# Strassen's seven products in the first FFN product of a transformer layer, with its output through DRAM

### What does this kernel compute?

```python
def _L0_attn_ref(hidden_states, Wq, bq, Wk, bk, Wv, bv, Wo):   # x: (4, 4096, 2048); 16 heads, 4 KV heads, D = 128
    q = hidden_states @ Wq.T + bq
    k = hidden_states @ Wk.T + bk
    v = hidden_states @ Wv.T + bv
    ...
    sq = elu_plus_one(q)
    sk = elu_plus_one(k)
    kv = jnp.einsum('bhsd,bhse->bhde', sk, v)
    qkv = jnp.einsum('bhsd,bhde->bhse', sq, kv)
    k_sum = sk.sum(axis=2)
    norm = jnp.einsum('bhsd,bhd->bhs', sq, k_sum)
    attn = qkv / (norm[..., None] + EPS)
    ...
    return attn @ Wo.T

def absmean_quant(w):
    scale = jnp.mean(jnp.abs(w))
    mask = (jnp.abs(w) >= scale * 0.7).astype(w.dtype)
    return jnp.sign(w) * mask

def _L0_ffn_ref(x, w1, b1, w2, b2):                            # w1: (8192, 2048), w2: (2048, 8192)
    w1_q = absmean_quant(w1)
    w2_q = absmean_quant(w2)
    h = jnp.einsum('bsd,fd->bsf', x, w1_q) + b1
    h = jax.nn.gelu(h, approximate=False)
    out = jnp.einsum('bsf,df->bsd', h, w2_q) + b2
    return out

x = _layernorm(x + _L0_attn_ref(x, ...), axis=-1)
x = _layernorm(x + _L0_ffn_ref(x, ...), axis=-1)
```

### What was edited?

The first product runs once over all 2048 tokens. Its work is cut into 64 quads `u`: a pair of hidden chunks (`j`) times a pair of 512-token blocks (`P`). Four quads are computed as before, with 64 matmuls each; 60 use Strassen's seven products of half the inner length (8 matmuls each). GpSimd makes five sums of weight blocks for each `j`. The sums of token blocks are made at the start, six into buffers of their own, four in place. ScalarE copies three products out of PSUM; VectorE and GpSimd combine the seven. Gelu's output goes to DRAM (`hd`) and is loaded again for the second product, which still runs in two passes of 1024 tokens. Ternary w1 and the transposed tokens are no longer stored and loaded again. Fewer of the 128 weight tiles are summed during attention, more beside the first product.

```diff
-NW_KV = 32
-NW_Q = 40
-NW_WO = 24
+NW_KV = 22
+NW_Q = 32
+NW_WO = 14
...
+NU = 64
+NU_CL = 4
+THR2_QUAD = 58
...
+    hd = nc.dram_tensor("hd", [2, 2, 128, 64 * 512], BF16, kind="Internal").ap()
...
+    def w_half_block(fc, hf):
+        return w1q_sb(fc)[:, hf * 1024:(hf + 1) * 1024]
+    def w_sum(j, i):
+        o = (j % 2) * 5120 + i * 1024
+        return rw8[:, o:o + 1024]
+    def xblk(P, hf, th):
+        o = (2 * P + th) * 8192 + hf * 4096
+        return r3[:, o:o + 4096]
+    def xsum(P, i):
+        o = (P * 3 + i) * 4096
+        return r1[:, o:o + 4096]
...
+    def tq(u, i):
+        o = 2560 + ((u % 2) * 4 + i) * 512
+        return rwf[:, o:o + 512]
...
+        load_w2(4)
+        e.wait_ge(d_hs[2], n_hs(31))
+        e.wait_ge(d_hs[3], n_hs(31))
+        load_hid(0, 0, 60, 64, d_ha[3])
+        e.wait_ge(v_q, n_q(63, VC12))
+        e.wait_ge(p_c, n_pc(63))
+        e.wait_ge(a_h, n_h(63, H22))
+        e.wait_ge(d_hs[1], n_hs(31))
+        for i in range(4):
+            load_w2(5 + i)
+            load_hid(0, 1, 16 * i, 16 * i + 16, d_hb[i])
...
+        e.wait_ge(t_z, 28)
+        load_hid(1, 0, 0, 12, d_ha[0])
...
+        def sum_block(j, i):
+            a11, a12 = w_half_block(2 * j, 0), w_half_block(2 * j, 1)
+            a21, a22 = w_half_block(2 * j + 1, 0), w_half_block(2 * j + 1, 1)
+            if i == Q5:
+                e.wait_ge(v_w1, 2 * j + 1)
+                if j >= 4:
+                    e.wait_ge(t_m, n_m(2 * (j - 2) + 1, M3))
+                e.tensor_tensor(w_sum(j, 0), a11, a12, ALU.add, saturate=False).then_inc(p_q)
+            else:
+                if i == Q1:
+                    e.wait_ge(v_w1, 2 * j + 2)
+                x, y, op, k = {Q1: (a11, a22, ALU.add, 1), Q6: (a21, a11, ALU.subtract, 2),
+                               Q7: (a12, a22, ALU.subtract, 3), Q2: (a21, a22, ALU.add, 4)}[i]
+                e.tensor_tensor(w_sum(j, k), x, y, op, saturate=False).then_inc(p_q)
+        def last_sums(u):
+            e.wait_ge(v_q, n_q(u, VC12))
+            e.tensor_tensor(tq(u, 3), tq(u, 3), tq(u, 2), ALU.add).then_inc(p_c)
+            e.wait_ge(p_c, n_pc(u) - 1)
+            e.tensor_tensor(tq(u, 3), tq(u, 3), tq(u, 1), ALU.subtract).then_inc(p_c)
+        for i in (Q5, Q1, Q6, Q7, Q2):
+            sum_block(2, i)
+        for u in range(NU_CL, NU):
+            j, P = u // 2, u % 2
+            if u > NU_CL:
+                last_sums(u - 1)
+            if j + 1 < 32:
+                for i in (Q5,) if P == 0 else (Q1, Q6, Q7, Q2):
+                    sum_block(j + 1, i)
+        last_sums(NU - 1)
...
+            for o, (th, par) in enumerate(((0, 0), (0, 1), (1, 0), (1, 1))):
...
+                for dc in range(16):
+                    ins = e.matmul(PB[CL_BANK[u][o]], w1q_sb(2 * j + par)[:, dc * 128:(dc + 1) * 128],
+                                   xblk(P, dc // 8, th)[:, (dc % 8) * 512:(dc % 8 + 1) * 512],
+                                   start=(dc == 0), stop=(dc == 15))
+                ins.then_inc(t_cl)
...
+        def product(u, i, w, x):
+            for dc in range(8):
+                ins = e.matmul(PB[m_bank(u, i)], w[:, dc * 128:(dc + 1) * 128], x[:, dc * 512:(dc + 1) * 512],
+                               start=(dc == 0), stop=(dc == 7))
+            ins.then_inc(t_m)
...
+            if P == 0:
+                e.wait_ge(p_q, n_qs(j, Q1))
+            if u < NU_CL + 2:
+                e.wait_ge(v_bs, 2 * P + 2)
+            if first:
+                e.wait_ge(a_h, 12)
+            elif u >= NU_CL + 2:
+                e.wait_ge(v_q, n_q(u - 2, VC12))
+            product(u, M1, w_sum(j, 1), xsum(P, 0))
+            if u < NU_CL + 2:
+                e.wait_ge(v_bs, 4 + 2 * P + 2)
+            if not first:
+                e.wait_ge(a_c, n_c(u - 1, C1))
+            product(u, M4, w_half_block(2 * j + 1, 1), xblk(P, 1, 0))
...
+            product(u, M5, w_sum(j, 0), xblk(P, 1, 1))
...
+            product(u, M6, w_sum(j, 2), xsum(P, 1))
...
+            product(u, M7, w_sum(j, 3), xsum(P, 2))
...
+            product(u, M2, w_sum(j, 4), xblk(P, 0, 0))
...
+            product(u, M3, w_half_block(2 * j, 0), xblk(P, 0, 1))
...
-                for t in range(2):
-                    for dc in range(16):
-                        ins = e.matmul(PB[F1_BANK[k % 4][t]], w1q_sb(k)[:, dc * 128:(dc + 1) * 128],
-                                       x1T(s, t, dc), start=(dc == 0), stop=(dc == 15))
...
+            elif q == 0:
+                e.wait_ge(a_abs, NW_ALL)
             elif q == W2_PRE:
-                e.wait_ge(t_h, 128)
+                e.wait_ge(t_m, n_m(62, M3))
...
+        e.wait_ge(a_x1T, 16)
+        e.tensor_tensor(xsum(0, 0), xblk(0, 0, 0), xblk(0, 1, 1), ALU.add).then_inc(v_bs)
+        e.tensor_tensor(xsum(0, 2), xblk(0, 1, 0), xblk(0, 1, 1), ALU.add).then_inc(v_bs)
+        e.wait_ge(a_x1T, 32)
+        e.tensor_tensor(xsum(1, 0), xblk(1, 0, 0), xblk(1, 1, 1), ALU.add).then_inc(v_bs)
...
+        tern_w1(4)
+        tern_w1(5)
+        e.wait_ge(v_bs, 4)
+        for P in range(2):
+            e.wait_ge(t_cl, 12 + 4 * P)
+            e.wait_ge(p_bs, P + 1)
+            e.tensor_tensor(xblk(P, 0, 1), xblk(P, 0, 1), xblk(P, 1, 1), ALU.subtract).then_inc(v_bs)
+            e.tensor_tensor(xblk(P, 1, 0), xblk(P, 1, 0), xblk(P, 0, 0), ALU.subtract).then_inc(v_bs)
+        def sum_c12(u):
+            e.wait_ge(t_m, n_m(u, M3))
+            e.tensor_tensor(tq(u, 2), PB[m_bank(u, M3)], tq(u, 2), ALU.add).then_inc(v_q)
+        for u in range(NU_CL, NU):
+            j, P = u // 2, u % 2
+            if u > NU_CL:
+                sum_c12(u - 1)
+            if u == THR2_QUAD:
                 make_threshold(1)
-        for q in range(W2_PRE):
+            if j + 1 < 32:
+                tern_w1(2 * (j + 1) + P)
+            elif u == NU - 1:
+                tern_w2(0, 0)
+            e.wait_ge(a_c, n_c(u, C5))
+            if u >= NU_CL + 2:
+                e.wait_ge(a_h, n_h(u - 2, H22))
+            e.tensor_tensor(tq(u, 3), tq(u, 1), tq(u, 2), ALU.subtract).then_inc(v_q)
+            e.wait_ge(v_q, n_q(u, VD))
+            e.tensor_tensor(tq(u, 0), tq(u, 0), tq(u, 3), ALU.add).then_inc(v_q)
+            e.wait_ge(t_m, n_m(u, M6))
+            e.wait_ge(v_q, n_q(u, VG))
+            e.tensor_tensor(tq(u, 3), PB[m_bank(u, M6)], tq(u, 0), ALU.add).then_inc(v_q)
+            e.wait_ge(t_m, n_m(u, M7))
+            e.wait_ge(v_q, n_q(u, VH))
+            e.tensor_tensor(tq(u, 0), PB[m_bank(u, M7)], tq(u, 0), ALU.add).then_inc(v_q)
+            e.wait_ge(t_m, n_m(u, M2))
+            e.tensor_tensor(tq(u, 1), PB[m_bank(u, M2)], tq(u, 1), ALU.add).then_inc(v_q)
+        sum_c12(NU - 1)
+        for q in range(1, W2_PRE):
...
+        def store_hid(u, half):
+            j, P = u // 2, u % 2
+            e.wait_ge(a_h, n_h(u, H21 if half == 0 else H22))
+            e.dma_start(out=hd[P, half, :, 2 * j * 512:(2 * j + 2) * 512],
+                        in_=hb_half(P, half)).then_inc(d_hs[2 * P + half], 16)
+        def gelu(u, half, par, src):
...
+            e.activation(hb(P, half, par), src, AF.Gelu,
+                         bias=b1_sb[:, 2 * j + par:2 * j + par + 1]).then_inc(a_h)
...
+        def copy_product(u, i, k, slot):
+            e.wait_ge(t_m, n_m(u, i))
...
+            e.activation(tq(u, slot), PB[m_bank(u, i)], AF.Copy).then_inc(a_c)
+        for u in range(NU_CL, NU):
+            halves = list(w_behind_u(u))
+            if u > NU_CL:
+                e.wait_ge(v_q, n_q(u - 1, VC12))
+                gelu(u - 1, 1, 0, tq(u - 1, 2))
+            copy_product(u, M1, C1, 0)
+            if u > NU_CL:
+                store_hid(u - 1, 0)
+            for h in halves[:1]:
+                abs_half(h)
+            copy_product(u, M4, C4, 1)
+            copy_product(u, M5, C5, 2)
+            if u > NU_CL:
+                e.wait_ge(p_c, n_pc(u - 1))
+                gelu(u - 1, 1, 1, tq(u - 1, 3))
+            for h in halves[1:]:
+                abs_half(h)
+            if u > NU_CL:
+                store_hid(u - 1, 1)
+            e.wait_ge(v_q, n_q(u, VF))
+            gelu(u, 0, 0, tq(u, 0))
+            e.wait_ge(v_q, n_q(u, VC21))
+            gelu(u, 0, 1, tq(u, 1))
```

More of the change, by code:

```diff
@@ L25, with w_behind_u @@
 W_KV0 = 6
-NW_KV = 32
-NW_Q = 40
-NW_WO = 24
+NW_KV = 22
+NW_Q = 32
+NW_WO = 14
 NW_ATT = NW_KV + NW_Q
 NW_FULL = NW_ATT + NW_WO
-NW_ALL = NW_FULL + 2 * (128 - NW_FULL)
-NW_HALF = NW_ALL - NW_FULL
+NW_HALF = 2 * (128 - NW_FULL)
+NW_ALL = NW_FULL + NW_HALF
 NW_COL2 = NW_ALL - 64
+NU = 64
+NU_CL = 4
+THR2_QUAD = 58
 def w_behind_kv(sc):
[L38 to L41, removed]
+    a = sc - W_KV0
+    return range(a, a + 1) if 0 <= a < NW_KV else range(0)
 def w_behind_q(n):
-    a = NW_KV + n // 2 + (n + 1) // 8
-    return range(a, NW_KV + (n + 1) // 2 + (n + 2) // 8)
+    return range(NW_KV + n // 2, NW_KV + (n + 1) // 2)
 def w_behind_wo(i):
[L50 to L58, removed]
+    a = NW_ATT + i // 3
```

(248 more changed lines are left out.)

129 lines of the change are left out of this document (32 added, 97 removed).

### Where does the old version spend its time?

The page is one execution under the profiler, slowest core; times in us unless marked ns, Lnnn a source line. Parts: engine busy times, 40 slices in busy tenths (PEclk is TensorE's granted clock), DMA queues, the critical chain, the costliest instruction groups (busy, mean ns, idle before and its releaser), DMA issues.

```text
span 2574.9 us, 30380 instructions; the slowest of 8 cores (2560.1 to 2574.9 us)
## 1 busy us (share of the span) xinstructions
PE 2505.6 (97%) x11780; PEld 1141.1 (44%) x11780; DVE 891.3 (35%) x907; ACT 620.6 (24%) x887; POOL 275.9 (11%) x333
## 2 busy tenths in 40 slices
PE   4999999999999999999999999999999999999998
PEld 1444444444444444444444444444444444444443
DVE  1222344444565555545774757020000000000021
ACT  0234677753323444412000000021221210000000
POOL 3000000003442000000221112010000000000000
PEclk9999999999999999999999999999999999999999
DMA  9995787797769999956885858255112110312253
GB/s 163 223 227 178 239 237 222 200 275 275 265 251 294 325 313 301 299 165 209 290 272 178 277 191 262 100 188 168 41 37 103 39 31 24 108 63 69 82 188 114
DMA packets 97949, 481.75 MB, mean 187 GB/s; under 512 B 12432, under 2 KB 12432, under 8 KB 59280
## 3 DMA queue, kind: packets, MB, share of 16 engines
q1 hardware_dynamic: 54432, 310.97, 37.1%
q0 software_dynamic: 33008, 145.77, 19.8%
q10 hardware_dynamic: 10368, 23.07, 3.4%
HBM read 431.53 MB, written 85.98 MB: 201 GB/s over the span
## 4 chain that ended last, share of the span: by engine, by line
PE 91%; DMA 5%; issue 1%; DVE 1%; ACT 1%; POOL 1%; DVEq 0%; POOLq 0%; ACTq 0%; SPq 0%
PE PB L657 34%; PE PB L679 30%; PE PB L577 8%; PE PB L614 6%; PE PB L693 4%; PE PB L541 3%; PE PB L551 3%; DMA RW<-wvh 1%; DMA MA<-w1h 1%; DMA MA<-w2h 1%; DMA R<-xres 1%; DMA x1s<-R 1%; ACT MA L918 1%; PE PB L564 0%; PE PB L566 0%
## 5 line engine op out<-in xcount | busy, mean ns | idle before, releaser
L679 PE MATMUL PB<-R 128*128 128x512 fp8e4 x2688 | 582.6, 379 | 0.0
L657 PE MATMUL PB<-R,MC 128*128 128x512 bf16 x2048 | 446.0, 381 | 3.6 <-ACT R L974 3.6
L679 PEld LDWEIGHTS PB<-R 128*128 128x128 bf16 x2688 | 263.4, 98 | 317.0 <-issue 0.5
L863 DVE TENSOR_TENSOR MC<-PB,MC 128x512 f32<-128x512 f32 x56 | 38.4, 685 | 824.1 <-PE PB L679 714.6
L657 PEld LDWEIGHTS PB<-R,MC 128*128 128x128 fp8e4 x2048 | 201.0, 98 | 247.3 <-issue 8.6
L1016 ACT ACTIVATE R<-PB,b_sb 128x512 bf16<-128x512 f32 x192 | 131.5, 686 | 456.5 <-PE PB L657 456.4
L577 PE MATMUL PB<-R,MB 128*128 128x512 bf16 x1024 | 235.3, 384 | 0.0
L657 PE MATMUL PB<-MA,MC 128*128 128x512 bf16 x1024 | 231.5, 379 | 0.0
L657 PE MATMUL PB<-MB,MC 128*128 128x512 bf16 x1024 | 231.5, 379 | 0.0
L779 DVE TENSOR_SCALAR MB<-MA,thr 128x2048 fp8e4<-128x2048 f32 x107 | 140.9, 1316 | 221.2 <-PE PB L657 130.2
L679 PE MATMUL PB<-R,RW 128*128 128x512 fp8e4 x800 | 174.9, 379 | 0.0
(11 more groups left out here) (112 smaller groups left out, 1763.3 us busy)
## 6 DMA issues: line engine op xcount, KB each, us to landing
MA<-w1h SPq DMA_DIRECT2D x128, 1024.0 KB, 7.2
MA<-w2h SPq DMA_DIRECT2D x65, 1024.0 KB, 8.0
MB<-w2h SPq DMA_DIRECT2D x64, 512.0 KB, 10.4
MB<-w2h SPq DMA_DIRECT2D x31, 1024.0 KB, 8.1
R<-xb POOLq DMA_DIRECT2D x32, 512.0 KB, 76.2
x1s<-R POOLq DMA_DIRECT2D x16, 1024.0 KB, 5.7
w1qd<-MC POOLq DMA_DIRECT2D x64, 256.0 KB, 7.5
MC<-w1qd SPq DMA_DIRECT2D x64, 256.0 KB, 2.6
```

The costliest lines, as they stand in the source:

```text
L657: ins = e.matmul(PB[F1_BANK[k % 4][t]], w1q_sb(k)[:, dc * 128:(dc + 1) * 128], x1T(s, t, dc), start=(dc == 0), stop=(dc == 15))
L679: ins = e.matmul(PB[F2_BANK[P][cc]], hid(fc)[:, c * 128:(c + 1) * 128], w2q_sb(s, g, q)[:, j * 512:(j + 1) * 512], start=(fc == 0), stop=( ...
L863: e.tensor_tensor(zt(i), PB[F2_BANK[c // 4][c % 4]], zt(i), ALU.add).then_inc(v_z)
```

### How long did it take before?

| | before |
|---|---|
| device time, median | 2588.54 us (2587.99 to 2899.27) |
| the profiled execution's own time | 2576.57 us |
| span of the profile (slowest core) | 2574.9 us |
| TensorE matmul busy | 2505.6 us (97%) |
| VectorE busy | 891.3 us (35%) |
| ScalarE busy | 620.6 us (24%) |
| GpSimd busy | 275.9 us (11%) |
| moved by DMA | 481.75 MB, mean 187 GB/s |

### What was expected?

The prediction took TensorE to bound the kernel at the first FFN product: 2588.5 us, less 103 for matmuls, plus 30 for reading hidden values back, less 3 for fewer weight sums in attention, gives 2513 us, range 2482 to 2555 us.

### Faster or slower?

Change in run time: +0.44%.

The changed kernel takes 2593.51 us (median of 18 runs; before 2587.29 us beside it). Its ratio to the kernel before is 1.0044, interval 1.0024 to 1.0063: slightly slower, within 2%, where 2513 us was forecast. In some executions of either kernel the cores of one die run slower; the medians hold these executions too, and the ratio leaves them out.

The account below looks back on a forecast made before the run.

Parts of the forecast that it names:

- The arithmetic: First FFN product: 60 of 64 quads fall from 64 matmuls to 56, saving 480 matmuls, 103 us, all on the path.
- The chain of sums should hide: Strassen quads: the other engines' sums and copies fit behind TensorE's 12.0 us, each bank having about eight products' time.
- VectorE's 7.8 us of work per quad: Strassen quads: one ternary tile (1.32 + 2.35 us) and six 512-column operations at about 0.69 us, some 7.8 us.
- The way to slower that was named: GpSimd's fp8 sums beside busy VectorE take twice as long, adding 230 us, near 2740 us; slower by over 2%: 0.08.
- The start of the second product: Reading hidden values back beside w2 and stores takes about 85 us where TensorE needs them after 51; 30 us counted.
- 4 us less ahead of the FFN (3 were forecast): Attention stages, ahead of the FFN: fewer weight sums there give back perhaps 3 us.

### Why was the prediction wrong?

**The arithmetic was right.** Seven products of eight matmuls instead of 64 in each of 60 quads save 480 matmuls, 103 us. TensorE's matmul time did fall by 81 us; the other 22 went into matmuls that took longer, at a mean granted clock of 0.981 where it was 0.993. With the loads of half tiles moved ahead of the w1 tile, the 60 quads took 729 us, where 60 times 56 matmuls of 0.216 us make 726.

**"The chain of sums should hide" failed.** This step added each engine's durations, saw VectorE at 7.8 us and ScalarE at 7 us of a 12 us quad, and called the rest slack. It did not follow who waits for whom around the loop, nor two engines at once. Its reason, that each PSUM bank has about eight products before it is needed again, did not hold either: TensorE waited 18.9 us for ScalarE's copies out of PSUM, and 30.6 us for GpSimd's weight sums, which the step had counted as busy time only. The main cause of the measured outcome is this: the quads took 801 us instead of 729, 72 us, because a ring closed over them. SyncE issues the half tiles of w2 only after VectorE's ternary of the same quad; ScalarE, in order, waits for such a tile (286 us in all) with its copies and Gelus behind it; VectorE's combination waits for the copies (112 us), and the next ternary follows the combination. That is 25.6 us per two quads in 28 of 57 spans of the trace, and 26.7 on average, against TensorE's 24.2. Moving those loads one place forward won 68 us and took nothing out of the computation.

**Durations were taken from engines that worked alone.** VectorE's 7.8 us of work per quad became 11.4: with GpSimd busy beside it, the ternary's second operation took 3.13 us instead of 2.35, and a sum of 512 columns from SBUF took 1.7 to 2.0 us instead of 0.69. With GpSimd's sums cut to 64 columns, the rest left out, both came back (2.352 and 0.692 us) and the quads took 734 us. So late loads and long operations were each necessary; removing either freed TensorE. VectorE's sums that read PSUM and one SBUF buffer stayed at 0.69 us throughout. The Trainium skill's page "SBUF — State Buffer", section "Who interferes with whom", says that a VectorE instruction with two SBUF inputs contends with a GpSimd instruction that reads SBUF, and one with at most one SBUF input outside the two-port modes does not. The trace agrees, with these 2.0 and 0.69 us. A ternary's first operation, with one SBUF tensor as input, grew too, from 1.28 us beside the short sums to 1.69; why is not shown.

**The way to slower that was named was near, and its size was off.** It had GpSimd's fp8 sums take twice as long as assumed, 31.6 us per two quads; that doubled the f32 sums as well, and the fp8 sums alone would have made 27.1. They took 2.26 us, just the time assumed; it was the f32 sums of 512 columns that took 2.3 and 3.0 us instead of 1.13, and GpSimd worked 21.9 us per two quads where 15.8 were counted. Its own work was not the limit: with the loads moved it was as busy, 545 of 600 us, and TensorE waited for none of its sums. How much it cost through VectorE, and how much through its own sums coming late, is not shown.

**The start of the second product was mis-sized: 49 us, not 30.** (The 27.7 MB counted there take 89 us at the 311 GB/s assumed, not 85.) The cause forecast was present: hidden values, w2 and stores fill the DMA engines (321 GB/s at a share of 0.98), and TensorE waits 35.5 us for ternary w2. The term left out is the clock: it was granted at 0.78 and 0.94 in the two 60 us windows in which TensorE stood still for 23.6 and 11.9 us. Their 84.5 us of busy time hold 329 matmuls, where 0.216 us each would make 391; the 62 missing are the other 13 to 14 us. A different order of the loads won 8 us, hardly beyond the noise; 9.4 MB less of hidden loads won 20 us and left 17.3 us of wait. So the bytes are a large part; what is behind the rest is not settled.

**A term was missing: the second pass.** The first product of the second token half used to stand between the two second products, 442 us in which the layer norm of the first half ran unseen. Without it, VectorE reaches the next evictions only after the eight chunks of that layer norm, the last of them 10 to 13 us apart, each waiting for its load, and TensorE waits 17.9 us near 2220 us, at a clock of 0.83. Interleaving the two won 19 us.

**The sum as it came out**, on core 4 of both kernels: 4 us less ahead of the FFN (3 were forecast), 39 us less in the first product, 70 us more in the second; 28 us more between their spans, 13 between the slowest cores, 0.44% or 11 us by the ratio. With half tiles ahead of w1 tiles, the other order of loads and the interleaved layer norm together the kernel took 0.9671 of the time before, 2489 us on that chip: a gain of the size forecast was there, but not in the change as it stood.

### What carries over to other kernels?

When an operation is cut on the busiest engine, do not add up the others engine by engine: walk once around the loop from each wait to what releases it, transfers included, and compare the length of that ring with the new, shorter period. Put loads that one engine needs ahead of loads that wait for another engine in the same in-order queue. And ask what the removed stage was hiding: a block of 442 us of TensorE work covers a layer norm and its transfers that nobody had to schedule.

### What did the runs show of the hardware?

With GpSimd's last two sums of each quad cut to 64 columns, the second of them took 0.32 us when it began just ahead of VectorE's ternary operation, and 2.31 us when it began 0.2 us behind it; it then ended 0.2 us after that operation (start, duration):

```profile
1199.68 0.32 POOL L569 TENSOR_TENSOR RW<-RW 128x64 f32<-128x64 f32 x1
1199.82 2.35 DVE L950 SCALAR_TENSOR_TENSOR MC<-MA,thr,MB 128x2048 fp8e4<-128x2048 f32 x1 [0.46 <-DVE MB L947]
...
1219.24 2.35 DVE L950 SCALAR_TENSOR_TENSOR MC<-MA,thr,MB 128x2048 fp8e4<-128x2048 f32 x1
...
1219.45 2.31 POOL L569 TENSOR_TENSOR RW<-RW 128x64 f32<-128x64 f32 x1
```

So the short sum was held up for as long as the other ran; over all 60 quads its median was 2.315 us. The Trainium skill's "SBUF — State Buffer", section "SBUF: two separate sides", describes the port pair that the two share as an exclusive lock for the whole instruction, not a split of bandwidth; this pair of rows agrees.
